# B, C and their sum spread in three row groups of TensorE, and the up-projection over 128 and 64 rows in pairs

**Trace summary.** The page is one execution under the profiler, slowest core; times in us unless marked ns, Lnnn a source line. Parts: engine busy times, 40 slices in busy tenths (PEclk is TensorE's granted clock), DMA queues, the critical chain, the costliest instruction groups (busy, mean ns, idle before and its releaser), DMA issues.

```text
span 351.5 us, 6267 instructions
## 1 busy us (share of the span) xinstructions
PE 299.7 (85%) x1714; PEld 166.7 (47%) x1714; DVE 289.5 (82%) x741; ACT 295.5 (84%) x624; POOL 199.5 (57%) x190
## 2 busy tenths in 40 slices
PE   0099997798788997896998899999999999999675
PEld 0033431235234463333662338585785783777343
DVE  3037899998889999999999998998446789679985
ACT  2339999889868899999996698954986999999996
POOL 6753017785877974954958669739100506415770
PEclk9999998599679999997999699999999999999989
DMA  6896000000000000000000000000000000000013
GB/s 158 127 263 122 1 0 2 0 1 2 2 0 1 1 2 0 1 1 2 1 0 1 3 0 1 6 0 2 1 3 2 2 1 3 0 14 24 1 35 114
DMA packets 7135, 7.88 MB, mean 22 GB/s; under 512 B 1643, under 2 KB 6138, under 8 KB 7098
## 3 DMA queue, kind: packets, MB, share of 16 engines
q1 hardware_dynamic: 5464, 5.71, 5.1%
q0 software_dynamic: 768, 1.57, 3.8%
q10 hardware_dynamic: 866, 0.17, 0.2%
HBM read 5.87 MB, written 1.57 MB: 21 GB/s over the span
## 4 chain that ended last, share of the span: by engine, by line
PE 62%; ACT 17%; issue 9%; DVE 7%; POOL 2%; DMA 1%; PEld 0%; DVEq 0%; ACTq 0%; PEldq 0%; POOLq 0%
PE bank L1053 11%; PE bank L1135 6%; PE bank L1059 5%; PE bank L1185 5%; PE bank L1154 4%; PE bank L1234 4%; PE bank L1198 3%; PE bank L1068 3%; PE bank L1220 3%; PE bank L1157 2%; PE bank L1042 2%; PE bank L1206 2%; PE bank L1075 2%; ACT pair L338 1%; ACT dl L346 1%
## 5 line engine op out<-in xcount | busy, mean ns | idle before, releaser
L1053 PE MATMUL bank<-ring,win 128*128 128x512 f32 x96 | 52.7, 676 | 5.2 <-issue 2.5
L2192 DVE SCALAR_TENSOR_TENSOR pair<-bank,cw,pair 128x500 f32<-128x500 f32 (+2 forms) x72 | 50.8, 736 | 4.6 <-ACT pair L338 2.6
L1894 POOL TENSOR_TENSOR arena<-arena 128x512 f32<-128x512 f32 x24 | 35.2, 1475 | 32.7 <-DVE arena L2241 19.1
L1876 POOL TENSOR_TENSOR arena<-arena,dl 128x512 f32<-128x512 f32 x24 | 30.9, 1306 | 14.9 <-DVE dl L2184 14.8
L1135 PE MATMUL bank<-wout,pair 128*128 128x192 f32 x192 | 35.1, 340 | 1.4 <-DVE arena L2216 0.9
L1135 PEld LDWEIGHTS bank<-wout,pair 128*128 128x128 f32 x192 | 32.4, 197 | 6.3 <-issue 3.8
L1888 POOL TENSOR_TENSOR pair<-pair,arena 128x512 f32<-128x512 f32 x24 | 34.2, 1454 | 0.0
L1903 POOL TENSOR_TENSOR most<-ms,half 128x1 f32<-128x1 f32 x16 | 8.7, 553 | 44.8 <-DVE ms L2370 44.7
L1053 PEld LDWEIGHTS bank<-ring,win 128*128 128x128 f32 x96 | 17.8, 206 | 32.7 <-issue 22.2
L1882 POOL TENSOR_TENSOR du<-dl,pair 128x512 f32<-128x512 f32 x24 | 30.9, 1309 | 1.1 <-DVE dmin L2201 1.0
L2222 DVE TENSOR_TENSOR_SCAN arena<-arena 128x512 f32<-128x512 f32 x24 | 30.1, 1261 | 0.6 <-ACT arena L393 0.4
(11 more groups left out here) (176 smaller groups left out, 827.7 us busy)
## 6 DMA issues: line engine op xcount, KB each, us to landing
out<-h SPq DMA_DIRECT2D x16, 96.0 KB, 1.6
win<-in_w SPq DMA_DIRECT2D x2, 384.0 KB
arena<-ffn_in_t SPq DMA_DIRECT2D x1, 768.0 KB, 7.1
wout<-out_w SPq DMA_DIRECT2D x2, 288.0 KB, 3.4
win_rest<-in_w SPq DMA_DIRECT2D x2, 192.0 KB
arena<-ffn_out_t SPq DMA_DIRECT2D x1, 384.0 KB, 9.7
wa<-w_qkv SPq DMA_DIRECT2D x1, 384.0 KB
h<-emb,idx POOLq DMA_INDIRECT x16, 5.3
```

The lines of the kernel that those rows point to most:

```text
L1053: nc.tensor.matmul(bank[:, IN_BANKS[j][m], :], win[:, j // NG, m * P:(m + 1) * P], xtr[:, j % 2, i, :], start=True, stop=False)
L1876: nc.gpsimd.tensor_tensor(relu_s[:, c, :], relu_s[:, c, :], dl[:, j % NG, c, :], ALU.subtract).then_inc(rest_done, 1)
L1894: nc.gpsimd.tensor_tensor(yv[:, c, :], yv[:, c, :], bx[:, c, :], ALU.add).then_inc(yv_done, 1)
L2192: nc.vector.scalar_tensor_tensor(acc, seqs(bank[:, IN_BANKS[j][c], :])[:, :, 0:LEN - tap], cw[:, j // NG, c, TAPS - 1 - tap:TAPS - tap], a ...
```

**Old kernel.**

| what | before |
|---|---|
| median of three runs | 353.76 us |
| profiled execution, its own time | 353.34 us |
| span of the profile | 351.5 us |
| TensorE matmuls (PE) | 299.7 us, 85% |
| ScalarE (ACT) | 295.5 us, 84% |
| VectorE (DVE) | 289.5 us, 82% |
| GpSimd (POOL) | 199.5 us, 57% |
| chain that ended last | PE 62%, ACT 17%, issue 9%, DVE 7% |

**Reference program.**

```python
def _mamba_block(x, ...):                       # twice; D_INNER 384, D_STATE 16, DT_RANK 12
    xr, res = jnp.split(x @ in_proj_w, 2, axis=-1)
    xr = silu(causal_conv4(xr) + conv_b)
    dt, Bm, Cm = jnp.split(xr @ x_proj_w, [DT_RANK, DT_RANK + D_STATE], axis=-1)
    delta = softplus(dt @ dt_proj_w + dt_proj_b)
    # h[t] = exp(delta*A)*h[t-1] + delta*B*u ; y = sum_n h*C + u*D
    y = _selective_scan(xr, delta, -jnp.exp(A_log), Bm, Cm, D)
    return y * silu(res) @ out_proj_w

def bitlinear(x, w, g):                         # feed-forward, twice
    x_q = activation_quant(rmsnorm(x, g))       # 8-bit steps per token
    return einsum('bsd,od->bso', x_q, weight_quant(w))   # weights -1, 0, 1
h = bitlinear(x, w_in, g_in)                    # 192 -> 1024: the up-projection
up, gate = jnp.split(h, 2, axis=-1)
return bitlinear(silu(gate) * up, w_out, g_out) # 512 -> 192
```

**Patch.** The sum of B times C is written to partitions 64 to 79 and the three spreads, over rows 0 to 15, 32 to 47 and 64 to 79, stand one behind the other in one function, behind the product of B and C. The up-projection splits its 192 rows as 128 and 64 instead of 96 and 96, and the 64-row parts of its two halves stand in opposite halves of the rows; the ternary weights are laid out as 128 rows of 1,536 columns instead of 96 of 2,048, loaded with four transfers instead of one. All tables of banks and the orders of the five engines are new.

```diff
-B_AT, C_AT, XM = 0, 32, 125
+B_AT, C_AT, G_AT, XM = 0, 32, 64, 125
...
-        wq1 = sb("wq1", [KP, KH, 2 * F], BF16)
+        wq1 = sb("wq1", [P, 3, F], BF16)
...
-        bc = sb("bc", [NS, 2, GT])
+        bc = sb("bc", [G_AT + NS, 2, GT])
...
-            def spread_b(j):
+            def spread_bcg(j):
                 pe.wait_ge(dbl_ready, j + 1)
+                pe.wait_ge(bc_ready, j + 1)
                 nc.tensor.matmul(bank[:, B_BANKS[j], :], picked0[B_AT:B_AT + NS, :], dbl[B_AT:B_AT + NS, j % 2, :],
                                  start=True, stop=True).then_inc(b_ready, 1)
-
-            def spread_cg(j):
-                pe.wait_ge(dbl_ready, j + 1)
-                pe.wait_ge(bc_ready, j + 1)
                 nc.tensor.matmul(bank[:, C_BANKS[j], :], picked0[C_AT:C_AT + NS, :], dbl[C_AT:C_AT + NS, j % 2, :],
                                  start=True, stop=True).then_inc(c_ready, 1)
-                nc.tensor.matmul(bank[:, G_BANKS[j], :], not_first[:, :], bc[:, j % 2, :],
+                nc.tensor.matmul(bank[:, G_BANKS[j], :], not_first[G_AT:G_AT + NS, :], bc[G_AT:G_AT + NS, j % 2, :],
                                  start=True, stop=True).then_inc(g_ready, 1)
...
-                    last = nc.tensor.transpose(bank[0:KP, TI_BANKS[s], k * P:(k + 1) * P],
-                                               xg[:, s % SG, k * KP:(k + 1) * KP], ident[:, :])
+                    last = nc.tensor.transpose(bank[:, TI_BANKS[s], k * P:(k + 1) * P],
+                                               xg[:, s % SG, k * (D - P):k * (D - P) + P], ident[:, :])
...
-            def project_up(s, half):
+            def project_up(s):
                 pe.wait_ge(qxt_ready, s + 1)
-                for k in range(KH):
-                    last = nc.tensor.matmul(bank[:, UP_BANKS[s][half], :], qxt[:, s % 2, k, :],
-                                            wq1[:, k, half * F:(half + 1) * F], start=(k == 0), stop=(k == KH - 1))
-                last.then_inc(up_ready, 1)
+                for half in (1, 0):
+                    nc.tensor.matmul(bank[:, UP_BANKS[s][half], :], qxt[:, s % 2, half, :], wq1[:, half, :],
+                                     start=True, stop=False)
+                for half in (1, 0):
+                    r = slice(64 * (1 - half), 64 * (2 - half))
+                    nc.tensor.matmul(bank[:, UP_BANKS[s][half], :], qxt[r, s % 2, 1 - half, :], wq1[r, 2, :],
+                                     start=False, stop=True).then_inc(up_ready, 1)
...
-            pe.wait_ge(delta_ready, 1)
-            spread_b(0)
             pe.wait_ge(delta_ready, 3)
-            spread_cg(0)
+            spread_bcg(0)
...
-                nc.vector.tensor_tensor(bc[:, j % 2, :], dbl[B_AT:B_AT + NS, j % 2, :],
+                nc.vector.tensor_tensor(bc[G_AT:G_AT + NS, j % 2, :], dbl[B_AT:B_AT + NS, j % 2, :],
                                         bank[C_AT:C_AT + NS, XP_BANKS[j], :], ALU.mult).then_inc(bc_ready, 1)
```

More of the change, by code:

```diff
@@ L59 @@
[L59 to L68, removed]
@@ new lines @@
+IN_BANKS = ((2, 3, 4, 5, 6, 7), (0, 1, 5, 2, 1, 7), (5, 4, 3, 1, 3, 2), (7, 4, 6, 5, 1, 2), (6, 1, 0, 5, 3,
+    1), (2, 7, 3, 0, 1, 4), (5, 2, 0, 3, 5, 1), (4, 2, 3, 6, 5, 7))
+XP_BANKS = (4, 7, 1, 6, 2, 7, 4, 6)
+S_BANKS = ((2, 6, 0), (5, 7, 4), (2, 0, 5), (2, 7, 4), (4, 6, 5), (1, 4, 3), (3, 6, 7), (0, 5, 1))
+B_BANKS = (2, 3, 0, 3, 0, 1, 1, 3)
+G_BANKS = (6, 7, 5, 0, 7, 2, 4, 0)
+C_BANKS = (0, 4, 3, 1, 6, 0, 7, 4)
+COUNT_BANKS = (3, 3, 0, 7, 5, 7, 5, 6)
+STATE_BANKS = (1, 1, 0, 5, 3, 1, 2, 0)
@@ new lines @@
+O_BANKS = ((1, 6), (5, 3), (6, 5), (6, 7), (4, 2), (2, 3), (3, 6), (2, 1))
+WSUM_BANK = 3
+TX_BANKS = ((2, 3), (1, 5), (2, 1), (5, 1))
+Q_BANKS = ((2, 6), (7, 5), (3, 4), (1, 1))
+K_BANKS = ((3, 4), (0, 2), (0, 1), (2, 7))
+V_BANKS = ((4, 6), (1, 3), (7, 5), (0, 3))
+SC_BANKS = ((7, 2, 3), (0, 4, 6), (5, 7, 2), (5, 7, 6), (6, 4, 7), (0, 2, 1), (3, 6, 4), (5, 6, 4), (2, 3, 4),
+    (1, 7, 5), (6, 0, 2), (4, 0, 2), (5, 2, 4), (1, 6, 0), (2, 4, 1), (3, 6, 0))
+PV_BANKS = (1, 1, 3, 2, 7, 0, 5, 6, 3, 1, 4, 3, 5, 7, 4, 7)
@@ new lines @@
+SUM_BANKS = (2, 6, 1, 7, 0, 5, 2, 3, 3, 7, 7, 3, 5, 7, 4, 5)
+TA_BANKS = (0, 2, 2, 1, 3, 0, 6, 0, 0, 4, 3, 5, 5, 1, 5, 7)
+PJ_BANKS = (0, 2, 4, 5, 1, 2, 4, 7, 4, 2, 7, 3, 3, 5, 5, 5)
+TI_BANKS = (3, 3, 7, 1, 6, 7, 4, 2, 1, 2, 4, 7, 0, 1, 3, 6)
+TH_BANKS = (5, 6, 7, 1, 6, 2, 1, 7, 5, 6, 2, 7, 2, 7, 4, 0)
+DN_BANKS = (3, 7, 0, 3, 6, 2, 4, 0, 1, 3, 5, 6, 1, 3, 5, 6)
+UP_BANKS = ((2, 6), (4, 1), (5, 6), (2, 1), (6, 0), (0, 7), (4, 3), (6, 0), (0, 2), (3, 4), (4, 1), (5, 2),
+    (0, 4), (4, 5), (1, 0), (3, 7))
@@ L619, in _ @@
             logarithm(0, 2)
+            scale(3)
+            decays(0, 0)
+            positive_part(1, 0)
             magnitude(1, 0)
+            exponential(1, 0)
+            one_plus(1, 0)
+            positive_part(1, 1)
+            decays(0, 1)
             magnitude(1, 1)
-            exponential(1, 0)
-            positive_part(1, 0)
             magnitude(1, 2)
-            positive_part(1, 1)
+            exponential(1, 1)
+            exponential(1, 2)
+            one_plus(1, 1)
             positive_part(1, 2)
[L627 to L631, removed]
             one_plus(1, 2)
+            decays(0, 2)
             logarithm(1, 0)
@@ L642, in _ @@
             silus()
+            silu_input(2, 0)
+            silu_input(2, 1)
+            silu_input(2, 2)
             silu_gate_in(2, 0)
@@ L676, in _ @@
             silu_input(3, 1)
+            silu_input(3, 2)
+            square_sums(4)
+            exponentials_and_logarithms()
+            decays(1, 2)
+            states_act(1)
+            scale(4)
+            silus()
             silu_gate_in(3, 1)
             silu_gate_in(3, 2)
-            silu_input(3, 2)
+            take_xt(4, 0)
+            take_xp(3)
             exponentials_and_logarithms()
-            states_act(1)
             decays(2, 0)
-            scale(4)
-            take_xp(3)
             decays(2, 1)
-            take_xt(4, 0)
             take_xt(4, 1)
             magnitude(3, 0)
+            magnitude(3, 1)
             exponential(3, 0)
+            exponential(3, 1)
+            magnitude(3, 2)
+            decays(2, 2)
+            exponential(3, 2)
+            first_tap(4, 0)
+            first_tap(4, 1)
+            states_act(2)
             positive_part(3, 0)
             positive_part(3, 1)
-            decays(2, 2)
-            magnitude(3, 1)
+            positive_part(3, 2)
             one_plus(3, 0)
[L695 to L699, removed]
             one_plus(3, 1)
-            exponential(3, 2)
             one_plus(3, 2)
-            first_tap(4, 1)
+            square_sums(5)
             logarithm(3, 0)
-            square_sums(5)
             first_tap(4, 2)
@@ L722, in _ @@
             scale(5)
+            magnitude(4, 0)
+            magnitude(4, 1)
             positive_part(4, 0)
@@ L1502, in _ @@
+            scores(2)
+            pe.wait_ge(delta_ready, 24)
             values(0)
-            pe.wait_ge(delta_ready, 24)
-            scores(2)
+            pe.wait_ge(sq_ready, 5)
+            spread_bcg(7)
             pe.wait_ge(sq_ready, 6)
+            count_short(7)
+            pe.wait_ge(flag_ready, 8)
+            pe.wait_ge(sq_ready, 8)
             scores(3)
-            pe.wait_ge(nm_out, 1)
+            pe.wait_ge(sq_ready, 9)
             turn_sums(0)
-            pe.wait_ge(sq_ready, 7)
@@ L1653, in _ @@
+            project_up(3)
+            pe.wait_ge(att_out, 9)
+            pe.wait_ge(qxt_ready, 5)
+            project_up(4)
+            pe.wait_ge(nm_out, 11)
+            turn_attention(9)
             turn_sums(10)
-            pe.wait_ge(attn_ready, 10)
-            turn_x(3)
-            pe.wait_ge(h_att, 8)
-            turn_attention(9)
             pe.wait_ge(nm_out, 12)
             turn_sums(11)
+            pe.wait_ge(sg_ready, 4)
             pe.wait_ge(y_done, 3)
+            turn_x(3)
@@ L1700, in _ @@
+            project_qk(3, 0)
+            pe.wait_ge(qxt_ready, 6)
+            pe.wait_ge(sg_ready, 5)
+            project_up(5)
+            pe.wait_ge(att_out, 11)
+            pe.wait_ge(qxt_ready, 7)
+            project_up(6)
+            pe.wait_ge(att_out, 12)
+            turn_hidden(0)
+            pe.wait_ge(y_done, 5)
             turn_hidden(1)
             pe.wait_ge(q_out, 14)
+            pe.wait_ge(sg_ready, 6)
+            project_qk(3, 1)
+            pe.wait_ge(sg_ready, 7)
@@ new lines, in _ @@
+            turn_hidden(3)
+            pe.wait_ge(qxt_ready, 10)
+            pe.wait_ge(sg_ready, 8)
+            project_up(8)
+            pe.wait_ge(attn_ready, 15)
+            pe.wait_ge(h_out, 1)
+            project_up(9)
+            pe.wait_ge(attn_ready, 16)
+            turn_attention(14)
+            pe.wait_ge(yt_ready, 3)
+            turn_attention(15)
+            pe.wait_ge(y_done, 8)
+            turn_hidden(4)
```

(204 more changed lines are left out.)

1372 lines of the change are left out of this document (594 added, 778 removed).

**Predicted.** TensorE was taken to bound the attention and feed-forward stage, VectorE the Mamba stage. Savings of 3.0, 3.5 and 1.5 us sum to 8.0; less 1.5 for new waits, this gave 347.3 us from 353.76, range 341.5 to 353.

**Effect.** The changed kernel takes 358.06 us, the median of four runs (357.86 to 359.97), against 353.23 us for the kernel before beside it. All times are medians of fast runs; one run of the first experiment, at 364.80 us, fell in the slow state and is left out.

A forecast was written before the change was run, and what follows sets the result against it.

The forecast's parts named there:

- The up-projection, 3.0 us: Up-projection on TensorE: two full matmuls and a concurrent pair replace four, saving 4.1 of 16.3 us, 3.0 on the path.
- The spreads, 3.5 us on the path: Spreads of B, C and the sum run concurrently, freeing 9 us of TensorE over eight chunks; 3.5 us counted.
- VectorE's passes over the weights, 1.5 us: VectorE's passes over the up weights hold 1,536 columns instead of 2,048: 1.5 of 6.2 us saved, where VectorE is full.
- The 1.5 us held back for new waits: Taken back from the gain: B waits for the product of B and C, and orders and banks are new throughout.
- The way to be slower that was named: Mamba stage: joined spread late for VectorE, three or four more input matmul groups at low clock; about 357 us, chance 0.12.

The follow-up runs named there:

- the first experiment: New matmul forms (spreads joined for five chunks, up-projection in pairs) put into the orders and banks of the kernel before; 361.0 us, ratio 1.0193.

**Why the prediction was wrong.**

**The main cause.** The change made the kernel 4.8 us slower because under its new orders and banks VectorE waits in the second Mamba layer, and because little of what the new matmuls save on TensorE lies on the path. The traces show where. A mark in each is the start of the last step size that VectorE computes for a chunk (chunks 4 to 7 are the second layer; us, one trace of each kernel, in the fourth row that of its slowest run):

| kernel | start to chunk 3 | chunk 3 to 6 | VectorE idle there | chunk 6 to the end |
|---|---|---|---|---|
| before | 126.1 | 63.3 | 1.7 | 162.2 |
| old orders, joined spread for five chunks | 128.7 | 63.5 | 1.8 | 162.3 |
| old orders, joined spread and up-projection in pairs | 130.0 | 63.5 | 1.8 | 165.9 |
| new orders and banks, old matmuls | 127.2 | 68.3 | 6.6 | 167.2 |
| changed kernel | 125.4 | 67.6 | 5.8 | 163.0 |
| changed kernel, one call of TensorE moved | 125.8 | 65.4 | 3.7 | 162.9 |

Between chunks 3 and 6 VectorE does 61.6 to 61.7 us of work in each of them. With the old orders the stretch takes 63.3 to 63.5 us, whichever the matmuls; with the new orders it takes 65.1 us or more in all five traces, with the old matmuls too. So the orders cost the time there, 4.3 of the 4.5 us by which the two spans differ (the old orders join the spreads of chunks 5 and 6, not that of chunk 4). The medians alone would not tell: new orders with old matmuls took 362.45 us, new matmuls in the old orders 361.0, both together 358.06, against 353.2 before. The work that left TensorE turned into idle time: it is busy for 295.1 us instead of 299.7, and idle for 60.9 instead of 51.8.

**What set the pace.** It was said that TensorE bounds the attention and feed-forward stage and VectorE the Mamba stage. The first holds: TensorE is busy for 50.00 of 50 us from 250 to 300 us after the change. The second holds for before only. That VectorE was busy for 48.91 of 50 us came from an order in which its inputs were there in time; with the new orders its idle time between chunks 3 and 6 rose from 1.7 to 5.8 us, with waits that a list of durations can't show.

**The up-projection, 3.0 us: this step failed.** It was counted that two full matmuls and a concurrent pair take three slots where four stood, a quarter less. Measured, a sequence takes 0.86 us instead of 0.865. The pair does run side by side, but its weights are loaded only as its matmuls begin, behind the full ones, and those of the next full matmuls only behind the pair, 0.1 us each way, which is the slot that was to be saved. The Trainium skill says in "TensorEngine Tiling (Array Packing)", under "Tiling Modes", "Key Properties", that changing the tiling mode drains TensorE. The trace agrees: the loads of the pair start at 297.49 us together with its matmuls, where those of four equal matmuls in a row ran under the matmuls ahead of them.

**The spreads, 3.5 us on the path: this step failed in its second half.** The concurrency is there, the three matmuls start within 0.01 us. That it is worth 3.5 us was read from the three places where the lone spread ended last in the chain. But a lone spread of B is also early, and a joined one can start only when the product of B and C is there. With the joined spread put into the old orders for five of the eight chunks, and nothing else, TensorE's busy time fell by 4.7 us and the kernel took 356.02 us, 2.8 more than before. In its trace VectorE waited 2.30 us for B at one chunk, and the stretch that holds this wait took 34.1 us instead of 31.8.

**VectorE's passes over the weights, 1.5 us: the size is right, the path is not shown.** They took 1.75, 1.02, 0.96 and 0.96 us after the change, 4.7 in place of 6.0 (the 6.2 of the forecast came from rounding up two of them), so 1.3 us. That this reaches the path no run shows: behind these passes, chunk 0's last step size started at 59.01 us before, and at 58.35, 59.32, 59.42 and 60.83 us in the changed kernel and its three variants, which have the same code up to there.

**The 1.5 us held back for new waits: the term that was mis-sized.** With the old matmuls the new orders and banks cost 9.3 us, six times that; in the changed kernel they cost 4.3 us between chunks 3 and 6. One piece is shown. At chunk 4 TensorE stood idle for 1.31 us ahead of the joined spread, the granted clock behind it fell to its lower level (1.2 of 2.4 GHz), and four input matmuls took 3.12 us instead of 1.98. With one call of 1.1 us moved into that gap the clock stayed at its upper level and the kernel took 356.09 us, 2.0 us less (ratio to before 1.0087, interval 1.0063 to 1.0110, against 1.0139 with 1.0104 to 1.0175). Clock and time went together in its runs as well: five had a mean granted clock of 0.955 and took 355.51 to 356.18 us, the sixth had 0.936 and took 357.68.

**The way to be slower that was named came near by luck.** It had a chance of 0.12 and 357 us as its time: the joined spread comes late for VectorE, and three or four more groups of four input matmuls run at the low clock. Both happened in part, but its sum does not give 357: three or four groups at 1.8 us each, with nothing gained, would be 359 to 361 us. Measured, the input matmuls took 55.0 us in all instead of 52.7, little more than one such group. The output projection, which was to keep its work, took 38.7 us instead of 35.1. And the wait of 2.30 us for B belongs to the joined spread in the old orders; in the changed kernel no product of VectorE waited over 0.5 us for a spread.

**What is not settled.** ScalarE's new order at chunk 5 looked guilty: a table load of 1.28 us stood on its path and not in its idle time. Putting it back shortened the stretch from chunk 4 to chunk 5 by 1.7 us in the trace and the kernel by 0.3, within the spread of the runs; in that trace most of the difference was lost ahead of chunk 4, in code that was left alone. On top of the moved call the kernel took 357.17 us, 1.1 more than without it, but the intervals overlap. So neither that this order costs time nor that it costs none is shown.

**What stays open.** 2.8 of the 4.8 us are left with the call moved. That kernel is 2.0 us ahead of the kernel before at the last step size of chunk 4, 0.8 us behind at that of chunk 5, 1.9 us behind at that of chunk 6 and 2.7 at the end of the span (354.2 against 351.5). Between chunks 5 and 6 the trace names a place: in the new order VectorE writes a flag directly ahead of reading it, and is idle for 1.51 us before its next product, where it was 0.28 us with the flag written earlier. All five traces with the new orders show this wait (1.51 or 1.52 us), and the stretch from chunk 5 to chunk 6 takes 19.5 to 19.8 us in them against 18.4 or 18.5 with the old orders. No run wrote the flag earlier, so what it is worth at the end was not tested. For the rest, between chunks 4 and 5 and behind chunk 6, no single place is known.

**What to carry to other kernels.**

When a kernel's orders and buffers are laid out by hand or search, they belong to the instructions they were laid out for: price a change that lays them out anew as a new kernel, and first run the new instructions in the old order and the old ones in the new order, since each can cost alone what the two together do not. Then compare the stretches between the same marks in all the traces: the totals here did not say which half was to blame, the stretches did. A saving on an engine counts only where that engine is full; elsewhere ask what the merged instruction must now wait for, and who was served by the early part. For matmuls over fewer rows, read from a trace what it costs to go in and out of them (here 0.1 us each way, a half slot of a 512-column bf16 matmul) before counting slots.

**What the runs showed of the hardware.**

- Two concurrent bf16 matmuls over 64 rows between matmuls over 128 rows took 0.32 us to the next start, and the two full ones ahead of them 0.54, against 0.216 for each of four equal ones: the switch ate the gain.
- 1.1 us of work moved into an idle gap of 1.31 us was worth about 2 us, with the granted clock behind it at 1.00 where it had been 0.62 on average over 3 us. In both traces of the new matmuls without the move the clock fell there, in both with it it did not. With the old matmuls in the same order a gap of 1.12 us stood there, and the four input matmuls behind it took 1.98 us.
- VectorE was idle for 1.51 us between writing a flag and the product behind the branch that reads it, and for 0.28 us where the flag had been written 4.5 us ahead of that product.
